# Two extra 512-column matmuls in each group of eight steps, in one of nine scatter passes of a graph network kernel

## The chip, the cores and the metric

The program runs on one core of one Trainium2 chip. The metric is the device time of one execution in microseconds (us). A run of the kernel is one execution; the time before is the median of three.

## The reference

Four graph layers work on 50000 nodes with 64 features and 50000 edges (`src`, `dst`), each one on a normalised input and added to it. What matters here is the second layer, which turns each edge into a message and sums the messages by the edge's source node:

```
h  = concat(p1[src], p1[dst]) @ pi_W1 + pi_b1        # p1 = tanh(p @ pp_W + pp_b)
h  = (h @ pi_W2).reshape(-1, 64, 8)
i2 = tanh(einsum('ecb,eb->ec', h, edge_attr_8) @ ii_W + ii_b)
out = p.at[src].add(i2)
```

The other three layers sum gathered node rows by edge in the same way (layer one twice, forward and back, the others once or twice), so that the kernel has nine such sums in all.

## The kernel before

Nodes lie as 128 partitions by 392 columns, edges (sorted beforehand on the chip, once by each end) as 392 tiles of 128. The program is a row of stages: sorting, then dense stages (normalise, transpose, multiply by weights) and passes in turn; at the end of each stage all engines wait for each other (`end_phase`, line 161).

A pass is one sum over edges. It has 392 + 392 = 784 steps, and a step is one matmul on TensorE in float32: the stationary operand is a 128 by 128 one-hot matrix that says which edge of a tile belongs to which node of a column, and the moving operand is 64 columns of edge rows (line 755). The hardware profile records two weight loads and two matmuls for each such float32 step. The steps are made in 98 groups of 8, and these roles work together:

- SyncE (`pass_sync`): brings batches of 8 edge tiles (a DMA of 256 KB for the pass here, line 679) into a ring of 8 batches, 4 ahead, and says that they are there (`landed`, line 694).
- GpSimd (`pass_gpsimd`, line 707): fetches rows with indirect DMAs in eight of the passes. In the pass that sums the edge messages (the fifth, table `t_m`, no index list: `q.idx is None`) it has nothing to do.
- VectorE (`pass_vector`, line 730): makes the 8 one-hot matrices of a group with one operation, into two buffers in turn; it waits for the group before the last to be done, then passes on the permission to start (`group_ready`, line 739).
- TensorE (`pass_tensor`): its sequencer loads the 16 offsets of a group into registers (line 750), waits for the one-hots and the permission (lines 752 and 753), and issues 8 steps. It adds into four banks of PSUM (columns 0 to 2047).
- ScalarE (`pass_scalar`): takes a finished bank to SBUF (line 776) and seeds the next (line 770), 49 times.

`key_bank` (line 713) puts the node numbers that VectorE compares with into PSUM from column 2048 for passes of one side and from column 3072 for passes of the other. The pass of the edge messages belongs to the first side. At the start of most passes TensorE opens the four banks with four matmuls of 512 float16 columns on constants (line 746): `lower16` is 128 by 128, `iota16` is 128 by 512.

Of the kernel before, what the change touches and what calls it, by code (L numbers as in the profile page):

```python
# [51 lines left out]
def build_program(nc, x_in, src_in, dst_in, attr_in, consts32, consts16, weights, w2t, iiw,  # L52
# [20 lines left out]
    with ExitStack() as ctx:  # L73
        def sb(name, shape, dt=f32):
            return ctx.enter_context(nc.sbuf_tensor(name, shape, dt))
# [7 lines left out]
        iota16 = sb("iota16", [P, 512], f16)  # L83
# [25 lines left out]
        PS = ctx.enter_context(nc.psum_tensor("PS", [P, 4096], f32))  # L109
        ident = c32[:, 0:P]  # L110
        pre_inc, pre_exc = c32[0:BLOCKS, P:P + 98], c32[0:BLOCKS, P + 98:P + 196]
        lower16, ones16 = mats16[:, 0:P], mats16[:, P:2 * P]
# [602 lines left out]
        def over_groups(e, step):  # L715

            for g in range(2):
                step(g, g)
            with e.Fori(1, GROUPS_OF_STEPS // 2) as i:
                step(2 * i, 0)  # L720
                step(2 * i + 1, 1)
# [20 lines left out]
        def pass_tensor(e, q, regs):  # L742

            if q.before is None:
                for b in range(BANKS):
                    ins = nc.tensor.matmul(PS[:, b * BANK:(b + 1) * BANK], lower16, iota16[:, 0:BANK], start=True, stop=True)
                ins.then_inc(banks_open, 1)

            def step(g, w):
                e.load(regs, step_at[q.part, ds(g * 2 * GS, 2 * GS)])  # L750
                at = [e.snap(r, min_val=0, max_val=m) for r, m in zip(regs, [ROWS - D] * GS + [BANKS * BANK - D] * GS)]
                e.wait_ge(group_onehots, q.g0 + g + 1)
                e.wait_ge(group_ready, q.g0 + g + 1)
                for u in range(GS):
                    ins = nc.tensor.matmul(PS[:, ds(at[GS + u], D)], onehot[w][:, u * P:(u + 1) * P], rows[:, ds(at[u], D)],  # L755
                                           start=False, stop=True, skip_group_check=True)
                ins.then_inc(group_done, 1)
            over_groups(e, step)
# [923 lines left out]
```

## Time and profile before

| what | value |
|---|---|
| median of 3 runs | 7992.89 us (7982.98 to 7994.33) |
| the profiled execution, its own time | 7984.97 us |
| its span, first to last instruction | 7982.9 us |
| mean granted TensorE clock over the span | 0.621 of full speed |

The profile is of one execution. A busy share is over the whole span, in which stages with different limits follow each other, so that a stage has to be read by itself. Matmuls overlap in the pipeline, and the recorded length of one includes time in it.

### The profile page before, as it was taken

What the parts mean: (1) busy time and instruction counts of PE and PEld (TensorE: products, weight loads), DVE (VectorE), ACT (ScalarE), POOL (GpSimd) and SP (SyncE); (2) the same over time, 40 slices, a digit from 0 to 9 for tenths busy, and PEclk for the clock granted to TensorE, in tenths of its full rate; (3) what the DMA queues carried; (4) which work ended last, traced back from release to release, by engine and by line L of the source; (5) the groups of instructions that cost most, each with busy time, mean ns of one, the idle gap of its engine ahead of it and who ended that gap; (6) DMA issues with size and microseconds to landing.
All of it is one profiled execution on the core that took longest, in us unless ns stands there. A gap on an engine that the chain in (4) does not pass through costs nothing. (4 is left out here: it accounts for less than half of the span.)

```text
span 7982.9 us, 119130 instructions
## 1 busy us (share of the span) xinstructions
PE 5155.1 (65%) x24437; PEld 4214.4 (53%) x24438; DVE 3872.6 (49%) x7087; ACT 1890.6 (24%) x4476; POOL 4837.4 (61%) x5002
## 2 busy tenths in 40 slices
PE   5654545477775777779455558967776766777673
PEld 1211111366665666665333338956666665666663
DVE  9988888422223222248566664362232256223225
ACT  6600000011110111115455552161141133112110
POOL 5567777577775777764777770027717732770773
PEclk8866666555555555559666765585585568559555
DMA  0011111111112111124111111131151133111114
GB/s 20 0 34 42 38 41 40 34 27 27 27 27 85 27 27 27 27 55 151 38 38 38 38 38 45 36 128 27 27 192 31 27 98 119 27 27 67 27 27 141
DMA packets 339749, 397.28 MB, mean 50 GB/s; under 512 B 159072, under 2 KB 167008, under 8 KB 339360
## 3 DMA queue, kind: packets, MB, share of 16 engines
q1 hardware_dynamic: 189088, 264.64, 10.0%
q0 software_dynamic: 150528, 131.36, 8.9%
q14 instruction: 110, 0.90, 0.0%
q8 instruction: 23, 0.38, 0.0%
HBM read 211.57 MB, written 182.44 MB: 49 GB/s over the span
## 5 line engine op out<-in xcount | busy, mean ns | idle before, releaser
L755 PE MATMUL PS<-work 128*128 x14112 | 3110.8, 422 | 1213.4 <-DVEq L739 1213.4
L755 PEld LDWEIGHTS PS<-work 128*128 128x128 f32 x14112 | 3039.5, 332 | 1289.0 <-issue 1289.0
L730 DVE TENSOR_TENSOR work<-iota,PS 128x1024 f32<-128x1024 f16 x882 | 1076.8, 1221 | 3236.4 <-issue 1894.9
L707 POOL DMA_INDIRECT work<-t_g,work x1568 | 1479.6, 944 | 583.4 <-issue 477.3
L707 POOL DMA_INDIRECT work<-t_y,work x784 | 739.7, 944 | 936.0 <-DMA work<-idx_d 697.6
L776 ACT COPY acc<-PS 128x512 f32 x441 | 258.1, 585 | 3754.9 <-PE PS L755 3754.9
L707 POOL DMA_INDIRECT work<-t_s,work x784 | 739.7, 944 | 650.8 <-DMA work<-idx_s 412.5
L891 PE MATMUL PS<-vmix,work 128*128 128x192 bf16 (+1 forms) x2352 | 508.2, 379 | 346.0 <-ACT work L914 343.1
L546 PE MATMUL PS<-work,upper 128*128 128x392 f16 x782 | 349.4, 447 | 494.5 <-DVE work L411 487.8
L1395 PE MATMUL PS<-w_sb,work 128*128 128x128 f32 x3528 | 469.2, 286 | 155.3 <-ACT work L1449 113.0
L1395 PEld LDWEIGHTS PS<-w_sb,work 128*128 128x128 f32 x3528 | 422.5, 195 | 240.2 <-issue 88.9
L546 PEld LDWEIGHTS PS<-work,upper 128*128 128x128 f16 x782 | 79.1, 101 | 871.0 <-DVE work L411 871.0
L891 PEld LDWEIGHTS PS<-vmix,work 128*128 128x128 bf16 x2352 | 285.5, 134 | 423.2 <-ACT work L914 373.6
L602 POOL DMA_INDIRECT tab_s<-work x392 | 387.0, 987 | 188.6 <-issue 114.6
L602 POOL DMA_INDIRECT tab_d<-work x392 | 397.1, 1013 | 119.5 <-issue 114.6
L863 POOL DMA_INDIRECT work<-t_a,work x392 | 383.4, 978 | 135.3 <-issue 116.4
L979 DVE TENSOR_REDUCE work<-work 128x64 f32<-128x576 f32 x392 | 444.7, 1134 | 32.6 <-ACT work L920 18.7
L863 POOL DMA_INDIRECT work<-t_c,work x392 | 377.4, 963 | 130.1 <-issue 130.1
L411 DVE CUSTOM_DVE_ANT_0 work<-PS,work 128x392 f32<-128x392 f32 x784 | 435.5, 555 | 0.2
L549 PE MATMUL PS<-work,mats 128*128 128x392 f16 x784 | 355.2, 453 | 8.1 <-DVE work L397 8.1
L288 DVE TENSOR_SCALAR work<-iota,acc 128x392 bf16<-128x392 f16 x784 | 340.0, 504 | 4.0 <-PE PS L506 2.5
L506 PE MATMUL PS<-work 128*128 128x392 bf16 x784 | 235.6, 402 | 135.9 <-DVE work L288 102.9
(187 smaller groups left out, 4811.7 us busy)
## 6 DMA issues: line engine op xcount, KB each, us to landing
r<-work SPq DMA_DIRECT2D x147, 256.0 KB, 2.3
work<-r SPq DMA_DIRECT2D x147, 256.0 KB, 2.7
work<-t_g,work POOLq DMA_INDIRECT x1568
t_y<-work SPq DMA_DIRECT2D x98, 256.0 KB, 2.0
t_s<-work SPq DMA_DIRECT2D x98, 256.0 KB, 2.0
work<-in_x SPq DMA_DIRECT2D x49, 256.0 KB, 3.3
t_g<-work SPq DMA_DIRECT2D x49, 256.0 KB, 2.0
t_g<-work SPq DMA_DIRECT2D x14, 896.0 KB, 5.4
```

Of the source, the lines that this page charges most:

```text
L288: v.tensor_scalar(oh_m[h][s], iota16[:, 0:COLS], r_m[:, ds(t + s * ETILES, 1)], None, ALU.is_equal).then_inc(deg_oh, 1)
L411: v.tensor_tensor_reduce(picked[s], PS[:, 512 * s:512 * s + COLS], oh_c[s][u], 1.0, 0.0, ALU.mult, ALU.add, posf[:, s * G4 + u:s * G4 + u ...
L546: mm(PS[:, 512 * s:512 * s + COLS], upper16[:, :], oh_c[s][(u - 1) % G4], start=False, stop=False, skip_group_check=True)
L549: mm(PS[:, 512 * s:512 * s + COLS], lower16, oh_c[s][u], start=False, stop=True, skip_group_check=True).then_inc(rk_low, 1)
L602: e.indirect_dma_start(out=tabs[s], out_offset=bass.IndirectOffsetOnAxis(ap=row_i[c][:, s * G4 + u:s * G4 + u + 1], axis=0), in_=pring[s][ ...
L707: e.indirect_dma_start(out=rows[:, (k * BT + u) * D:(k * BT + u + 1) * D], out_offset=None, in_=q.table, in_offset=bass.IndirectOffsetOnAx ...
L730: nc.vector.tensor_tensor(onehot[w].rearrange("p (u k) -> p u k", u=GS), iota16[:, 0:P].unsqueeze(1).to_broadcast([P, GS, P]), key_bank(q) ...
L755: ins = nc.tensor.matmul(PS[:, ds(at[GS + u], D)], onehot[w][:, u * P:(u + 1) * P], rows[:, ds(at[u], D)], start=False, stop=True, skip_gr ...
L863: e.indirect_dma_start(out=out_[:, u * D:(u + 1) * D], out_offset=None, in_=table, in_offset=bass.IndirectOffsetOnAxis(ap=ends_at[h][:, k: ...
L891: ins = mm(out_, ht_r[par][:, (k // 2) * P:(k // 2 + 1) * P], vmix[:, k, c], start=(k == 0), stop=(k == 2))
L979: v.tensor_reduce(pre_r[slot][:, u * D:(u + 1) * D], zb_r[par].rearrange("p (b c) -> p c b", c=D), AX.X, ALU.add).then_inc(pre_ready, 1)
L1395: ins = mm(MULT[c.h][k][:, g * P:(g + 1) * P], src[:, g * P:(g + 1) * P], W[name], start=not biased, stop=True, skip_group_check=biased)
```

## The change

In the pass that sums the edge messages, and in no other, TensorE makes one more matmul ahead of the steps 0 and 4 of each group: the stationary operand is the constant `lower16`, the moving operand 512 columns of the constant `iota16`, both float16, and the result goes to PSUM columns 3072 to 3583, which nothing reads in this pass. It has no wait and no signal of its own. With 98 groups, that makes 196 matmuls and 196 weight loads.

```
                 for u in range(GS):
+                    if q.idx is None and u % 4 == 0:
+                        nc.tensor.matmul(PS[:, 3072:3584], lower16, iota16[:, :], start=True, stop=True)
                     ins = nc.tensor.matmul(PS[:, ds(at[GS + u], D)], onehot[w][:, u * P:(u + 1) * P], rows[:, ds(at[u], D)],
                                            start=False, stop=True, skip_group_check=True)
```

## Rows read from the trace of the kernel before

**Rows 1.** The page: span, busy line of TensorE, granted clock in 40 slices.
```profile
span 7982.9 us, 119130 instructions
PE 5155.1 (65%) x24437; PEld 4214.4 (53%) x24438; DVE 3872.6 (49%) x7087; ACT 1890.6 (24%) x4476; POOL 4837.4 (61%) x5002
PEclk8866666555555555559666765585585568559555
```

**Rows 2.** Busy time by stretch: just before the message pass, the pass, another pass.
```profile
core 0: us, PE busy (x) PEld busy (x) DVE busy (x) ACT busy (x) POOL busy (x), PEclk, DMA share, GB/s
4836.00:4840.50 4.50, 0.00 (x0) 0.00 (x0) 0.70 (x2) 1.44 (x3) 0.00 (x0) 0.53 0.60 182
4840.50:5175.00 334.50, 334.42 (x1568) 334.43 (x1568) 118.35 (x97) 54.60 (x93) 0.00 (x0) 0.50 0.12 36
...
2600.00:3000.00 400.00, 283.79 (x1284) 276.47 (x1284) 98.12 (x81) 46.96 (x80) 302.47 (x321) 0.50 0.15 27
```

**Rows 3.** Waits in the message pass: who, for whom, us in total, times, longest.
```profile
ACT acc L776 <- PE PS L755: 277.4, 49, 10.4
DVE work L730 <- PE PS L755: 211.1, 96, 2.8
PEld PS L755 <- issue: 9.6, 1, 9.6
PE PS L755 <- DVEq L739: 9.1, 1, 9.1
```

**Rows 4.** Timeline of one group and a half in the message pass.
```profile
4960.47 1.22 DVE L730 TENSOR_TENSOR work<-iota,PS 128x1024 f32<-128x1024 f16 x1 [2.19 <-PE PS L755]
...
4963.89 1.22 DVE L730 TENSOR_TENSOR work<-iota,PS 128x1024 f32<-128x1024 f16 x1 [2.20 <-PE PS L755]
4963.91 0.58 ACT L776 COPY acc<-PS 128x512 f32 x1 [5.51 <-PE PS L755]
4964.63 0.59 ACT L770 COPY PS<-acc 128x512 f32 x1
```

**Rows 5.** Timeline of TensorE (PE) and its weight loads (PEld) in the sorting stage.
```profile
386.59 1.56 PE L529 MATMUL PS<-work 98*128 98x392 f32 x2
387.95 4.13 PE L533 MATMUL PS<-work,mats 98*128 98x392 f16 x12
391.87 0.49 PE L527 MATMUL PS<-c,work 98*128 98x98 f32 x2
...
387.30 0.15 PEld L533 LDWEIGHTS PS<-work,mats 98*128 98x128 f16 x1 [0.32 <-issue]
...
391.54 0.65 PEld L527 LDWEIGHTS PS<-c,work 98*128 98x128 f32 x2 [0.17 <-issue]
```

**Rows 6.** Timeline of TensorE at the start of the last dense stage.
```profile
7212.84 3.78 PE L1395 MATMUL PS<-w_sb,work 128*128 128x128 f32 x16 [0.84 <-ACT work L1447]
7216.41 1.06 PE L1368 MATMUL PS<-c,work 128*128 128x128 f32 x4
7218.42 3.78 PE L1395 MATMUL PS<-w_sb,work 128*128 128x128 f32 x16 [0.95 <-ACT work L1447]
...
7223.55 2.05 PE L1395 MATMUL PS<-w_sb,work 128*128 128x128 f32 x16 [0.85 <-ACT work L1447]
```

**Rows 7.** Busy time by stretch there: before and after the clock rose.
```profile
7212.00:7222.20 10.20, 8.41 (x37) 8.02 (x38) 1.29 (x2) 1.85 (x3) 0.00 (x0) 0.50 0.07 26
7222.20:7240.00 17.80, 12.92 (x104) 11.52 (x103) 7.23 (x12) 6.25 (x11) 0.00 (x0) 1.00 0.20 74
```

**Rows 8.** Matmuls of line 746 in another pass: ns min/median/max, first and last start.
```profile
L746 PE MATMUL PS<-iota,mats x4: 607/634/634, 2541.2 to 2542.4; 128*128 128x512 f16 x4
```

**Rows 9.** TensorE's sequencer loading a group's offsets, first three after the start.
```profile
L750 PEldq TENSOR_LOAD <-step_at x3: 1107/1110/1111, 4841.6 to 4847.6; - x3
```

**Rows 10.** Batches of messages read in the pass: DMA issues, and their landing.
```profile
L679 SPq DMA_DIRECT2D work<-t_m x49: 328/333/433, 4836.8 to 5120.8; - x49
...
DMA to landing us min/median/max: 2.6/2.7/4.4
```

More of the change, by code:

```diff
@@ L754, in step @@
                 for u in range(GS):
+                    if q.idx is None and u % 4 == 0:
+                        nc.tensor.matmul(PS[:, 3072:3584], lower16, iota16[:, :], start=True, stop=True)
                     ins = nc.tensor.matmul(PS[:, ds(at[GS + u], D)], onehot[w][:, u * P:(u + 1) * P], rows[:, ds(at[u], D)],
```

## Prediction, written before the changed kernel was run

> **What bounds the kernel now.** I read the page first. TensorE is busy 65% of the span, and the clock granted to it stands at 0.5 to 0.6 in most slices [rows 1]. Both are averages over stages, so I cut out the one that is edited. The message pass runs from 4840.5 to 5175 us, 334.5 us long. In it the matmul row of TensorE is busy 334.42 us, its weight loads 334.43 us, VectorE 118 us, ScalarE 55 us and GpSimd nothing, at a clock of 0.50 throughout [rows 2]. An ordinary pass with indirect DMAs (2600 to 3000 us) shows TensorE at 284 of 400 us and GpSimd at 302: there TensorE has idle time that more work could fill, here it has none.
>
> The waits of the pass say the same: TensorE waits once, at the start (9.1 us), while VectorE waits 96 times (211.1 us) and ScalarE 49 times (277.4 us) for it [rows 3]. So TensorE alone sets the length of this pass, and what is added to its array is added to the kernel. The pass ends at a barrier, and nothing later can make up for it.
>
> What a step is made of: 1568 recorded matmuls in 334.42 us are 0.2133 us each, two to a step, so 0.427 us a step and 3.413 us a group of eight. VectorE shows the same beat, 4960.47 to 4963.89 [rows 4]. Is it the columns or the weights that take the 0.2133 us? At the same clock, 16 float32 matmuls of 128 columns take from 7212.84 to 7216.41, 0.223 us each [rows 6]: twice the columns, nearly the same pace. The columns therefore don't set the pace of a step; the loading of float32 weights does. And 392 float32 columns take (387.95 − 386.59) / 2 = 0.68 us, 392 float16 columns (391.87 − 387.95) / 12 = 0.327 us [rows 5], or 0.83 ns a float16 column and 1.73 ns a float32 one. The 64 columns of a recorded matmul then stream for about 64 × 1.7 = 0.107 us, and in the other 0.107 us of each beat the array waits for weights.
>
> **The change part by part.** It removes and moves nothing. It adds 98 × 2 = 196 matmuls and as many weight loads, all on TensorE's queue.
>
> *Columns.* 512 float16 columns at 0.83 ns are 0.427 us; the matmuls of line 746, the same operands, start (2542.4 − 2541.2) / 3 = 0.4 us apart at clock 0.50 [rows 8]. Can a part of it hide? An extra matmul is one piece of 0.427 us, and the gaps are pieces of 0.107 us, so it fits in one gap only.
>
> *Its own weights.* The float16 load before line 533 starts at 387.30 and lasts 0.15 us, while the float32 matmul of line 529 still streams until 387.95 [rows 5]. So it can run beside the step's last matmul; I cost it at nothing. If that cover is gone, it is up to 0.15 us.
>
> *The next float32 weights.* At 391.54 the loads of line 527 start, beside the last float16 matmul, and the next matmul starts at 391.87, which is when that matmul's 0.327 us are over [rows 5]. So 0.2133 us of float32 load hide completely under 0.427 us of an extra matmul, and the first step after it starts without waiting.
>
> *Sum for one.* Today, from the start of one float32 matmul to the next: 0.213 us. With an extra one between: 0.107 (the float32 columns) + 0.427 (the extra) = 0.534 us. Added: 0.320 us. That is also the lower bound at this clock, since only one gap can be filled. The upper bound is what nothing hidden gives: 0.427 us with the gap kept, and 0.58 us if its own weights are exposed too. I take 0.320 us, because rows 5 show both covers at work between the same two types.
>
> *Sum.* 196 × 0.320 = 62.7 us; with 0.427 us it is 83.7 us, with 0.58 us 113.7 us. A group becomes 3.413 + 0.64 = 4.05 us.
>
> The Trainium skill, "TensorE: Matmul & The Clock Gate", section "The mechanism" in Part 3, says that weight loads overlap with running matmuls only where they go to other rows of the array. By that rule neither cover exists here, and the sum would be the upper bound, 113.7 us; rows 5 and the even pace in rows 6 speak against it in this kernel.
>
> *The others.* VectorE's 1.22 us of one-hots and ScalarE's 1.17 us of copies are off the path and get more room with a longer group [rows 4]. Messages arrive 2.7 us after issue, four batches ahead [rows 10]. TensorE's sequencer takes (4847.6 − 4841.6) / 2 = 3.0 us a group when the array does not hold it back, 1.11 us of it for loading offsets [rows 9]; against 4.05 us it is hidden. The PSUM columns written are read by nobody in this pass. All these cost nothing as long as a group lasts over 3 us.
>
> **The rivals.**
>
> *The clock rises (the other side).* The extra columns make the array denser, and the clock may go from its lower level, 1.2 GHz (0.50), to 2.4 GHz (1.00). For it: the dense stage, where 16 and 4 matmuls of 128 columns follow each other, went to 1.00 at 7222.20, and its 16 matmuls fell from 3.78 to 2.05 us [rows 6, 7]. Against it: the pass shows a TensorE that is recorded busy for 334 us without a gap and still at 0.50 [rows 2], and the dense stage had run bursts much fuller of columns than the changed pass, with pauses of about 1 us, for 10 us at 0.50 before the rise [rows 7]. With the change TensorE still waits for weights between seven of the eight float32 matmuls of four steps, where the dense bursts waited between none, and so it stays nearer to the pass as it is; I take 0.50. Nor does it start high: TensorE is idle for 9.1 us ahead of the first step [rows 3], and in the last 4.5 us of that the clock is already 0.53 on the mean [rows 2].
> If it rose, the array would need 4.05 / 2 = 2.0 us a group, and the sequencer would become the bound: 3.0 us and what four more issues take. If an extra matmul costs the sequencer as much as a whole step, (3.0 − 1.1) / 8 = 0.24 us, it is 3.5 us; if nothing, 3.0. A step also has register work that an extra has not, so I take 3.1: 98 × (3.413 − 3.1) = 31 us saved, time 7954 us, bounds 7945 to 7993. It decides from the point where the clock stays up for about two thirds of the groups (62.7 / (62.7 + 31)).
>
> The same page of the Trainium skill, in "Why this matters for your kernels", advises to keep TensorE busy without gaps to get the full clock. By that rule the pass would stand at 1.00 already; its 0.50 with a full busy row [rows 2] disagrees, so busy records alone don't carry this rival.
>
> *Nothing hides.* The same mechanism at 0.427 to 0.58 us: 84 to 114 us, time 8069 to 8099 us. For it: loads and matmuls of different types alternate here 196 times with float32 one-hots, which no row shows in just this order. Against it: rows 5.
>
> *No change.* The extras would disappear in the gaps. For it: half of the pass is gaps. Against it: one piece of 0.427 us in pieces of 0.107. Time 7985 to 7993 us. Also here: a clock that goes up and down, so that loss and gain cancel.
>
> **How the numbers follow.** The profiled execution took 7984.97 us, 8 us under the median of the three runs, 7992.89. By its own time the sum is 7984.97 + 62.7 = 8047.7; from the median it is 8055.6. I say 8051. Chances: 0.320 us each at the low clock 0.72; nothing hidden 0.11; clock rises 0.12; no change 0.05. A difference under 0.2% (16 us) is about what a measurement of this kernel cannot tell from none. The range takes the first case from the fastest run shown (7982.98 + 62.7 = 8045.7) with some room below, 8038, and reaches up to 83.7 us on the median and a little beyond, 8082, which takes in the nearer half of the second case; what is left out is the clock's rise, no change and the dearest price, near 0.2. Slower: 0.72 + 0.11, 0.83; same 0.06; faster 0.11.
>
> **What the profile after would show.** Right: a pass of about 397 us, at 0.50 throughout; VectorE's one-hots every 4.05 us with some 2.8 us of waiting for TensorE; the float32 matmul behind an extra starting 0.43 us after it; dense stages and other passes as they were. Wrong: a clock of 1.00 in the pass with one-hots every 3.1 us (first rival), or one-hots every 4.3 us or more (second).

## The result, and the profile after

The changed kernel takes 8051.8 us (median of 4 runs, 8042.23 to 8052.94) against 7992.98 us (the kernel before, now the median of 4 runs): a ratio of 1.0074, with a 95% interval of 1.0061 to 1.0086, so it is slower, by 59 us or 0.74%. The forecast was 8051 us.

Busy time by stretch of the changed kernel: the time just before the message pass, the pass, and another pass.

```profile
core 0: us, PE busy (x) PEld busy (x) DVE busy (x) ACT busy (x) POOL busy (x), PEclk, DMA share, GB/s
4836.00:4843.60 7.60, 0.00 (x0) 0.00 (x0) 2.21 (x2) 3.45 (x7) 0.00 (x0) 0.60 0.41 133
4843.70:5241.10 397.40, 397.38 (x1764) 379.66 (x1764) 118.36 (x97) 54.62 (x93) 0.00 (x0) 0.50 0.10 30
2600.00:3000.00 400.00, 283.88 (x1283) 276.55 (x1284) 98.20 (x81) 46.96 (x80) 302.48 (x321) 0.50 0.15 27
```

The pass grew from 334.5 to 397.4 us, by 62.9 us; it holds 1568 + 196 = 1764 matmuls, TensorE is still busy without a gap, and the clock is 0.50 as before [rows 2]. The other pass is as it was. The spans differ by 8050.9 − 7982.9 = 68.0 us in the two profiled executions; the 5 us that the pass does not account for lie outside of it (its first step comes at 4843.7 instead of 4840.5) and are within what runs of one kernel differ.

Waits in the pass after, the four longest, and then TensorE and VectorE in order of time in it.

```profile
ACT acc L778 <- PE PS L757: 340.1, 49, 11.7
DVE work L730 <- PE PS L757: 272.3, 96, 3.2
PEld PS L756 <- issue: 9.7, 1, 9.7
PE PS L756 <- DVEq L739: 9.2, 1, 9.2
```
```profile
5001.73 0.63 PE L756 MATMUL PS<-iota,mats 128*128 128x512 f16 x1
5002.15 1.81 PE L757 MATMUL PS<-work 128*128 x8
5003.75 0.63 PE L756 MATMUL PS<-iota,mats 128*128 128x512 f16 x1
5004.18 0.53 PE L757 MATMUL PS<-work 128*128 x2
```
```profile
4998.06 1.22 DVE L730 TENSOR_TENSOR work<-iota,PS 128x1024 f32<-128x1024 f16 x1 [2.83 <-PE PS L757]
5002.10 1.22 DVE L730 TENSOR_TENSOR work<-iota,PS 128x1024 f32<-128x1024 f16 x1 [2.83 <-PE PS L757]
```

Line 755 is now line 757, and the extra matmul is line 756. VectorE and ScalarE wait for TensorE the same 96 and 49 times, 61 and 63 us longer in total [rows 3]: all that was added went to TensorE's array, and the others only wait more. From one extra to the next (four steps) it is 5003.75 − 5001.73 = 2.02 us; four steps alone took 1.707, so an extra costs 0.31 us by these two rows, which are rounded to 0.01 us, and 62.9 / 196 = 0.321 us by the pass. The float32 matmul behind it starts 0.42 us after it, and the beat of VectorE is 4.04 us instead of 3.42 [rows 4].

Single records around the extra at 5001.73, from short windows of the same trace, show where the time goes:

```profile
5001.41 0.33 PEld L757 LDWEIGHTS PS<-work 128*128 128x128 f32 x1
5001.51 0.26 PEld L756 LDWEIGHTS PS<-iota,mats 128*128 128x128 f16 x1
5001.51 0.42 PE L757 MATMUL PS<-work 128*128 x1
5001.73 0.34 PEld L757 LDWEIGHTS PS<-work 128*128 128x128 f32 x1
5002.26 0.63 PE L757 MATMUL PS<-work 128*128 x2
```

The next float32 load starts together with the extra, at 5001.73, and so runs under it. By these records the extra itself starts 0.22 us behind the float32 matmul ahead of it (5001.51), where the prediction had 0.107. The second float32 matmul behind the extra (5002.26) starts 0.11 us behind the first (5002.15), where the usual beat is 0.213. From 5001.51 to 5002.26 it is 0.75 us, which is the prediction's 0.534 + 0.213: the total agrees, the places within it do not, unless the record of a float32 matmul begins with its wait for weights, which no row here settles.

### The profile page after: what moved, and what is told of

The parts are those of the page before. It is cut to its first block and busy times, and to the rows that moved or that the text cites. A ratio compares the mean times of both kernels' runs of the same rounds, so it can differ in the third digit from the quotient of the medians.

```text
span 8050.9 us, 119522 instructions
## 1 busy us (share of the span) xinstructions
PE 5216.6 (65%) x24633; PEld 4256.8 (53%) x24634; DVE 3872.4 (48%) x7087; ACT 1890.2 (23%) x4476; POOL 4838.1 (60%) x5002
## 5 line engine op out<-in xcount | busy, mean ns | idle before, releaser
L757 PEld LDWEIGHTS PS<-work 128*128 128x128 f32 x14112 | 3084.5, 332 | 1296.5 <-issue 1279.0
```

## The experiments

All are compared with the kernel before; a pass is timed in the profile from its first step.

**Is it the columns or the weights that an extra pays for?** Two kernels make the extra narrower:

```
-                        nc.tensor.matmul(PS[:, 3072:3584], lower16, iota16[:, :], start=True, stop=True)
+                        nc.tensor.matmul(PS[:, 3072:3328], lower16, iota16[:, 0:256], start=True, stop=True)
```

> The extra matmul has 256 columns instead of 512, still 196 of them. Theory (the float32 weight load of the next step starts when the extra starts streaming and takes 0.213 us): an extra streams 0.213 us after 0.107 us of float32 columns, and the weights are ready just as it ends, so each adds 0.107 + 0.213 - 0.213 = 0.107 us, 21 us in all, the pass 355.6 us instead of 334.7, one-hots every 3.63 us, time about 8014 us. Rival (an extra's columns are simply added to the beat): 0.213 us each, 42 us, pass 376 us, 8035 us. Clock 0.50 by both.

The other has `PS[:, 3072:3200]` and `iota16[:, 0:128]`.

> The extra matmul has 128 columns. Theory: it streams 0.107 us, but the next float32 weights start loading only when it starts and take 0.213 us, so it adds 0.107 us, the same as with 256 columns: 21 us, pass 355.6 us, one-hots every 3.63 us, about 8014 us. Rival (an extra fills the gap of 0.107 us that the array has in each beat, so that only columns beyond the gap cost): 0 us, pass 334.7 us, 7993 us. Clock 0.50 by both.

Measured: 8009.4 us with 256 columns and 8007.4 us with 128, both a ratio of 1.0023 (1.0014 to 1.0033). The passes, 256 columns first, as busy time by stretch:

```profile
4846.90:5202.40 355.50, 355.50 (x1764) 355.38 (x1763) 118.27 (x97) 54.68 (x93) 0.00 (x0) 0.50 0.12 34
```
```profile
4848.30:5203.90 355.60, 355.60 (x1764) 355.38 (x1763) 118.33 (x97) 54.68 (x93) 0.00 (x0) 0.50 0.12 34
```

Halving the columns changes nothing, 355.5 and 355.6 us, as the theory says to a tenth of a microsecond; both rivals (376 and 334.7 us) are out. The weight loads of TensorE are busy 355.38 us, all of the pass: with a narrow extra the loads are the bound, and the extra's columns, up to 256 of them, run beside the next float32 load. What the 0.107 us is stays open. The theory takes it for the columns of the float32 matmul ahead of the extra. It can as well be the extra's own float16 load: in the changed kernel the float32 loads on either side of it start 0.32 us apart (5001.41 and 5001.73 above) instead of 0.213, and it has its place in the 0.107 us between. No experiment changed one of the two without the other. In the changed kernel, with 512 columns, the loads are busy 379.66 of 397.4 us: there the extra's columns outlast the load.

**What do more of them do?** One extra in two steps instead of one in four:

```
-                    if q.idx is None and u % 4 == 0:
+                    if q.idx is None and u % 2 == 0:
```

> An extra matmul of 512 columns ahead of every second step instead of every fourth: 392 of them. If the clock stays at 0.50: 392 x 0.320 = 125 us, pass 460 us, one-hots every 4.69 us, about 8118 us. If the clock rises: the array needs 4.69 / 2 = 2.35 us a group, less than the sequencer's 3.0 us and its four more issues of 0.03 to 0.24 us, so one-hots every 3.1 to 4.0 us, pass 306 to 390 us, 7964 to 8048 us; I lean to the clock rising in a part of the pass at least, because float32 matmuls then wait for weights at only three of four places.

Measured: 8105.7 us, ratio 1.0146 (1.0129 to 1.0163).

```profile
4846.80:5306.60 459.80, 459.80 (x1960) 424.59 (x1959) 118.13 (x97) 54.67 (x93) 0.00 (x0) 0.50 0.09 26
```

The price holds (125.3 us for 392 extras, 0.320 us each), and the clock did not rise in any part of the pass: I had leaned the wrong way.

**Does the start decide the clock?** TensorE is idle for 9 us before the first step of the pass. This kernel is the changed one, with matmuls on constants put there:

```
             if q.before is None:
                 ...
                 ins.then_inc(banks_open, 1)
             ...
+            if q.idx is None:
+                e.wait_ge(z_used, ETILES)
+                for _ in range(30):
+                    nc.tensor.matmul(PS[:, 3072:3584], lower16, iota16[:, :], start=True, stop=True)
             over_groups(e, step)
```

> The changed kernel with 30 matmuls of 512 columns on constants issued ahead of the first step of the message pass, in the time in which TensorE is idle (they wait until VectorE has read the last edge tile's products from that bank). The steps and the extras are those of the changed kernel. Theory that the steps' own pattern fixes the clock: 0.50 soon after the first steps, pass 397 us from the first step as in the changed kernel, time 8052 us plus 0 to 5 us. Rival (the pattern keeps whichever level it starts with, since at 2.4 GHz the same columns come in fewer us): clock 1.00 through the pass, a group bound by the sequencer at 3.0 to 3.5 us, pass 294 to 343 us, time 7952 to 8005 us.

Measured: 7958.8 us, ratio 0.9963 (0.9949 to 0.9977), some 90 us less than the changed kernel (+59 and −31 us, each against the kernel before as it ran beside it) and faster than the kernel before. The stretch ahead of the pass, the pass, and TensorE in order of time ahead of it and within it:

```profile
4832.00:4841.70 9.70, 7.12 (x34) 2.88 (x31) 4.19 (x6) 4.13 (x10) 0.00 (x0) 1.00 0.33 105
```
```profile
4841.80:5151.10 309.30, 224.32 (x1764) 204.82 (x1763) 118.27 (x97) 54.62 (x93) 0.00 (x0) 1.00 0.14 39
```
```profile
4831.44 1.03 PE L746 MATMUL PS<-iota,mats 128*128 128x512 f16 x4
4833.87 6.65 PE L763 MATMUL PS<-iota,mats 128*128 128x512 f16 x30 [1.40 <-DVE work L977]
4841.70 0.38 PE L756 MATMUL PS<-iota,mats 128*128 128x512 f16 x1 [1.18 <-DVEq L739]
...
4892.18 0.38 PE L756 MATMUL PS<-iota,mats 128*128 128x512 f16 x1 [1.05 <-issue]
4892.39 1.02 PE L757 MATMUL PS<-work 128*128 x8
4893.25 0.38 PE L756 MATMUL PS<-iota,mats 128*128 128x512 f16 x1
4893.46 1.00 PE L757 MATMUL PS<-work 128*128 x8
4895.19 0.38 PE L756 MATMUL PS<-iota,mats 128*128 128x512 f16 x1 [0.72 <-issue]
...
4898.53 0.38 PE L756 MATMUL PS<-iota,mats 128*128 128x512 f16 x1 [1.05 <-issue]
```

The clock is 1.00 in the 9.7 us ahead of the first step, in which the 30 matmuls run, where it was 0.53 and 0.60 on the mean just ahead of it in the kernels before and after. The same 1764 matmuls that ran at 0.50 in the changed kernel then run at 1.00 from the first to the last. TensorE is recorded busy for 224.32 / 98 = 2.29 us of a group and idle for the other 0.87 us, with "issue" named as what it waits for: its sequencer sets the group, at 309.3 / 98 = 3.16 us. The groups start 3.01 and 3.34 us apart in turn (4892.18, 4895.19, 4898.53); two groups are one round of the loop.

**Is the start alone enough?** The same 30 matmuls in the kernel before, without extras among the steps; and with one extra in eight steps (`u == 0` in place of `u % 4 == 0`).

> The kernel before with only the 30 matmuls ahead of the first step, and no extras among the steps. Theory (the start decides the level, but the extras are needed to hold it): the clock starts at 1.00 and falls to 0.50 within the first few groups, the pass then goes on at 3.41 us a group, about 334 us, and the time is 7985 to 7995 us, the same as before. Rival (the start alone is enough, the extras do nothing for the clock): 1.00 through the pass, one-hots every 3.0 us, pass about 295 us, 7950 us, faster than with the extras.

> The 30 matmuls ahead of the first step, and one extra of 512 columns in eight steps instead of one in four (98 in all). If half the extras hold the clock: 1.00, a group of 3.0 to 3.1 us, pass about 300 us, 7950 us. If they don't: 0.50 after the first groups, 98 x 0.320 = 31 us more than before, pass 366 us, about 8021 us. I take the second for likelier, 0.6.

Measured: 7984.1 us without extras, ratio 0.9992 (0.9982 to 1.0002); 8013.1 us with one in eight, ratio 1.0031 (1.0019 to 1.0042). The passes, cut where the clock falls, without extras first:

```profile
4845.40:4849.80 4.40, 3.61 (x31) 3.49 (x31) 2.29 (x2) 0.00 (x0) 0.00 (x0) 1.00 0.86 291
4849.90:5179.10 329.20, 328.29 (x1539) 327.98 (x1538) 116.03 (x95) 54.61 (x93) 0.00 (x0) 0.50 0.12 33
```
```profile
4840.40:4847.60 7.20, 5.58 (x47) 5.22 (x46) 3.52 (x3) 1.18 (x2) 0.00 (x0) 1.00 0.62 216
4847.70:5204.10 356.40, 355.81 (x1621) 347.03 (x1620) 114.70 (x94) 53.44 (x91) 0.00 (x0) 0.50 0.10 30
```

In both the first steps run at 1.00, and the clock falls 4.4 and 7.2 us later and does not come back within the pass. So for the pass at 1.00 with one extra in four both the start and the extras are needed; with half as many, the extras cost what they cost at 0.50 (the pass of 363.7 us is 29.2 us longer than before; 98 × 0.320 is 31 us, and the first 7.2 us at 1.00 gave back a little).

**More extras with the start, and an extra in each step without it.** The kernel with the 30 matmuls and one extra in two steps (`u % 2 == 0`); and the changed kernel with the condition on `u` taken away, so that all 784 steps have an extra.

> The 30 matmuls ahead of the first step, and one extra of 512 columns in two steps (392 in all), the extras that left the clock at 0.50 without the start. Theory: 1.00 from the start on; the array needs 2.35 us a group, the sequencer sets the group: 3.17 us with two extras was measured against 3.0 us with none, so 0.08 us for an extra, 3.17 + 2 x 0.08 = 3.33 us; pass about 328 us, 7975 us. Rival (the number of extras costs the sequencer nothing): 3.17 us, 7959 us. Rival (the clock falls all the same): 4.69 us a group, 8110 us.

> One extra of 512 columns ahead of each step (784 in all), with no matmuls ahead of the first step. If the clock stays at 0.50, as it did with an extra in two steps: 784 x 0.320 = 251 us, 8240 us. If it rises by itself, as float32 matmuls wait for weights at half of the places only and the array is nearly full: a group of 8 x (0.427 + 0.320) / 2 = 2.99 us on the array, and 3.0 + 8 x 0.08 = 3.65 us by the sequencer, pass about 358 us, 8016 us. I take the second, 0.7.

Measured: 7962.0 us, ratio 0.9963 (0.9950 to 0.9975), for one in two with the start; 7970.4 us, ratio 0.9976 (0.9967 to 0.9986), for one in each without it. The first, then the second cut where the clock rises:

```profile
4845.10:5154.70 309.60, 255.65 (x1960) 231.11 (x1959) 118.30 (x97) 54.63 (x93) 0.00 (x0) 1.00 0.14 39
```
```profile
4842.50:4847.00 4.50, 4.50 (x19) 4.05 (x19) 0.99 (x1) 0.00 (x0) 0.00 (x0) 0.50 0.83 291
4847.10:5156.70 309.60, 306.74 (x2334) 279.55 (x2332) 117.26 (x96) 54.63 (x93) 0.00 (x0) 1.00 0.12 35
```

One extra in two steps is the pattern that stayed at 0.50 for 460 us without the start; with it the pass takes 309.6 us at 1.00. And the densest pattern climbs by itself, 4.5 us after its first step; from there TensorE is busy for 306.74 of 309.60 us, so that the array itself is near its limit. The group takes the same 3.16 us with 2 and with 4 extras (309.3 and 309.6 us), so that an extra costs the sequencer nothing that can be seen; my 0.08 us an extra was wrong, and with it the 8016 us that I gave for the densest pattern.

## Why the prediction was right

**What bounds the pass.** Right: an addition to the array came out in the pass's length in full, with no other engine's work changed.

**The price of an extra.** The sum 0.107 + 0.427 − 0.213 = 0.320 us was measured within 0.001 us in two kernels (62.9 us for 196, 125.3 us for 392), and the narrow extras, in which the load is the longer term, cost the 0.107 us that the same sum gives. That the next float32 load runs under the extra, which I took from rows 5, is shown: both start at 5001.73, and 256 columns cost no more than 128. That the extra's own load costs nothing is not shown. I took it from rows 5 too, where a load runs beside a float32 matmul of 392 columns; in this pass the loads are busy 334.43 of 334.5 us [rows 2], so one more has no idle time to go to. If the 0.107 us is that load, my term for the float32 columns only happened to have the same size, and that the sum came out so exactly is in part luck.

The Trainium skill, "TensorE: Matmul & The Clock Gate", section "The mechanism" in Part 3, has the rule that the prediction took its dearest price from, that loads overlap only with matmuls on other rows; the same section also says that a load is pulled ahead of running matmuls where it goes to a background weight buffer. The first does not hold for these full-height operands, which cost 62.9 us and not 113.7; the second agrees with the load that starts at 5001.73.

**The clock.** It stayed at 0.50, as forecast, but the reason that I weighed most was only half of it, so that this part too was in some measure luck. I held the pattern to be too far from the dense bursts to raise the clock. From a low start that is so, and only the extra in each step climbed; but the same pattern runs at 1.00 for 309 us if it starts there. What decides between these two is the remark that I made in passing, that TensorE is idle before the first step and the clock is down when the steps begin. In the runs with one extra in four and in two steps the pattern kept the level that it found, although at 1.00 TensorE was idle for 0.87 us of each group (one in four) and at 0.50 not at all.

**The price of the rival.** Its mechanism was right where it was made to happen: the sequencer became the bound. The forecast was 31 us saved, and the medians of the kernel with the start and its comparison (7958.8 and 7989.8) are 31 us apart, but that the two agree is chance: the pass itself became shorter by 334.5 − 309.3 = 25.2 us, and the other 6 us lie outside of it and are not explained. The group was 3.16 instead of 3.1 us, not because of the extras, which cost nothing that can be seen there; rows 9 show only the first groups, 3.0 us apart, and in the loop every second group took 3.34 us.

**Sum.** 62.7 us by the forecast, 62.9 us in the pass and 59 us between medians; runs of one kernel lie some 10 us apart, and no part of the 4 us is explained further.

## What to carry to other kernels

A row that is busy without a gap says which engine sets the end, but not what the engine is busy with: here, by the estimate of 0.107 us of columns in a beat of 0.213, half of the array's time went to float32 weight loads, and one comparison (the pace at 64 and at 128 columns) told it. Cost an inserted matmul by what its neighbours already wait for, not by its own length. When extra work is meant to raise the clock, look at the level at which its stage starts: filling the idle time ahead of the stage turned a loss of 59 us into a gain of 31, with the same loop.

## What the runs showed of the hardware

The granted clock depends on what came before as well as on the work: 1764 matmuls in one order ran 397 us at 0.50 when TensorE had been idle before, and 309 us at 1.00 when it had not; 1960 of them 460 us and 310 us. The next float32 weights loaded under a running matmul: an extra of 128 and one of 256 columns cost the same 0.107 us at 0.50. At 1.00 TensorE's sequencer set the pace of a group at 3.16 us, and it was the same with two and with four additional matmuls on constant operands; the loads of a group's offsets take 1.11 us of it [rows 9].
